# Two transformer layers on one core: work between the layers moved into layer 0's last slots and into the expert loop

### Which function is being tuned?

```python
    x = L0_attn_hidden_states
    xn = _layernorm(x, axis=-1)
    s = _L0_attn_ref(xn, ...)          # conv, 16 heads of 64, softmax in chunks of 64 keys
    g = _silu(_L0_ffn_ref(xn, ...))    # top-1 of 8 experts by the mean of 128 tokens
    x = x + s * g
    xn = _layernorm(x, axis=-1)
    s = _L1_attn_ref(xn, ...)          # causal, 8 heads of 64
    g = _silu(_L1_ffn_ref(xn, ...))
    x = x + s * g

def _L1_ffn_ref(hidden_states, router_w, router_b, w1, b1, w2, b2):   # E = 16, K = 4, width 256
    logits = hidden_states @ router_w + router_b
    probs = jax.nn.softmax(logits, axis=-1)
    topw, topi = jax.lax.top_k(probs, K)
    topw = topw / jnp.sum(topw, axis=-1, keepdims=True)
    combine = jnp.sum(jax.nn.one_hot(topi, E, dtype=hidden_states.dtype) * topw[..., None], axis=2)
    def body(acc, expert):
        w1e, b1e, w2e, b2e, ce = expert
        hmid = jax.nn.gelu(x @ w1e + b1e, approximate=False)
        return (acc + (hmid @ w2e + b2e) * ce[:, None], None)
    out, _ = jax.lax.scan(body, jnp.zeros_like(x), (w1, b1, w2, b2, c.T))
```

### Which lines change?

- Norm: sums, centring, variance of batches 0 to 2 run on VectorE in layer 0's slots (h modulo 32 = 4, 6, 8 of the next batch), their squares on ScalarE, their scaling and turning at h = SLOTS. Batch 3 is normed, turned and routed inside the first 16 experts.
- Expert weights: loaded in four groups of 4 experts, the load starting when all but the last pair of heads has its products (before: once all of x was turned). ScalarE casts them by groups; the lesser halves move from VectorE to GpSimd, as do those of x.
- Routing: 24 tiles (batches 0 to 2) at h = SLOTS + 1, 8 tiles (batch 3) in the expert loop.
- Bias: the shares of four tiles are turned into 16-row pieces and multiplied by the second bias inside the expert loop, one of eight rounds per chunk, in place of eight rounds ahead of it.
- The expert loop is written out for all 128 experts on every engine; its first two products up are issued at h = SLOTS + 3. Several buffers change places (`ring`, `v1`, `rt`, `top8`, `carry`).

The core of the diff:

```diff
...
-        share = spare[:, 2 * S:2 * S + BANK].rearrange("p (t e) -> p t e", e=E1)
-        carry = spare[:, 2 * S + BANK:3 * S].rearrange("p (t e) -> p t e", e=E1)
+        share, carry = [att_t[i][:, 4:8, :].rearrange("p a c -> p (a c)").rearrange("p (t e) -> p t e", e=E1) for i in range(2)]
         acc = spare[:, 3 * S:3 * S + BANK].rearrange("p (t c) -> p t c", c=C)
-        top8 = spare[:, 3 * S + BANK:3 * S + BANK + NT * 8].rearrange("p (t e) -> p t e", e=8)
+        top8 = wk_dup[:].rearrange("p k c -> p (k c)")[:, 0:NT * 8].rearrange("p (t e) -> p t e", e=8)
 
...
+        GROUPS = 4
+        PER = E1 // GROUPS
+        small = flat1[:, 0:E1 * F1].bitcast(F16)
+        whole_chunks = row_chunks[:].rearrange("p j q -> p (j q)").bitcast(F16)
+
+        def lesser_group(which, g):
+
+            n = 2 * g + which
+            return whole_chunks if n == 0 else small[:, (n - 1) * PER * F1:n * PER * F1]
+
+        def lesser(which, e):
+
+            return lesser_group(which, e // PER)[:, e % PER * F1:(e % PER + 1) * F1]
+
...
+        def normed_x(L, b):
+
+            return xn[:, b * T:(b + 1) * T, :] if L == 0 else turned_x[b]
...
+            return 6 if L and u // W1B == B - 1 else u % 2
...
-            sp.wait_ge(x_ready, B * 2)
+            sp.wait_ge(pv_psum, (SLOTS // 2 - 1) * U)
+            for g in range(GROUPS):
+                some = slice(g * PER, (g + 1) * PER)
+                sp.dma_start(up_w[:, some, :], w1_1[some].rearrange("e c f -> c e f")).then_inc(experts1_loaded[g], 16)
+                for f in range(F1 // P):
+                    sp.dma_start(down_w[:, some, f, :],
+                                 w2_1[some, f * P:(f + 1) * P, :].rearrange("e p c -> p e c")).then_inc(experts1_loaded[g], 16)
+            sp.wait_ge(share_ready, 2)
             sp.dma_start(pos2[0:D, :], pos_t).then_inc(pos_loaded, 16)
             sp.dma_start(pos2[D:P, :], pos_t).then_inc(pos_loaded, 16)
-
-            sp.wait_ge(xt_psum, 2 * B * W1B)
-            sp.dma_start(up_w, w1_1.rearrange("e c f -> c e f")).then_inc(experts_loaded, 16)
-            for f in range(F1 // P):
...
+            chain(pool_step, nc.gpsimd.memset(carry[:], 1.0), pool, step)
+            nc.gpsimd.memset(carry[:, :, 0:1], 0.0).then_inc(masks_ready, 1)
...
+            def smaller_x(b):
+
+                pool.wait_ge(x_hi_ready, b + 1)
+                nc.gpsimd.tensor_tensor(x_lo[:, b * S:(b + 1) * S], xnt[:, b, 1:S + 1], x_hi[:, b * S:(b + 1) * S],
+                                        ALU.subtract).then_inc(x_lo_ready, 1)
+
+            def smaller_weights(g):
+
+                some = slice(g * PER, (g + 1) * PER)
+                for which, (whole, leading) in enumerate(((up_w, up_hi), (down_w.rearrange("p e f c -> p e (f c)"),
+                                                                         down_hi.rearrange("p e f c -> p e (f c)")))):
+                    n = 2 * g + which
+                    pool.wait_ge(w_hi_ready, n + 1)
+                    if n:
+                        pool.wait_ge(w_lo_ready, n)
+                    else:
+                        pool.wait_ge(zb_psum, SLOTS)
+                    nc.gpsimd.tensor_tensor(lesser_group(which, g).rearrange("p (e f) -> p e f", e=PER), whole[:, some, :],
+                                            leading[:, some, :], ALU.subtract).then_inc(w_lo_ready, 1)
+
+            smaller_x(0)
+            for g in range(GROUPS):
+                smaller_weights(g)
+            for b in range(1, B):
+                smaller_x(b)
...
+            def leading_x(b):
+
+                act.wait_ge(xt_copied, B * W1B + (b + 1) * W1B)
+                nc.scalar.copy(x_hi[:, b * S:(b + 1) * S], xnt[:, b, 1:S + 1]).then_inc(x_hi_ready, 1)
+
+            def leading_weights(which, g):
+
+                some = slice(g * PER, (g + 1) * PER)
+                act.wait_ge(experts1_loaded[g], 16 * 3)
+                if which and g >= GROUPS // 2:
+                    act.wait_ge(var_ready, 2 * B)
+                whole, half = ((up_w, up_hi), (down_w, down_hi))[which]
+                nc.scalar.copy(half[:, some], whole[:, some]).then_inc(w_hi_ready, 1)
...
+            def bias_sums(u):
+
+                act.wait_ge(ct_psum, u + 1)
+                if u:
+                    act.wait_ge(b2_psum, u)
+                nc.scalar.copy(att_t[0][0:E1, 0:4, :].rearrange("p a b -> p (a b)"), ps[0:E1, 7, :]).then_inc(ct_ready, 1)
+                act.wait_ge(b2_psum, u + 1)
+                nc.scalar.copy(gate1[:, 4 * u:4 * u + 4, :].rearrange("p a b -> p (a b)"), ps[:, 6, :]).then_inc(b2_ready, 1)
+
...
+            def at_expert(n):
+
+                middle(n)
+                if n == 1:
+                    square(1, B - 1)
+                if n == 2:
+                    bias_sums(0)
+                if n == 4:
+                    root(1, B - 1)
+                    leading_weights(1, 2)
+                    leading_weights(0, 3)
+                if n == 5:
+                    leading_weights(1, 3)
+                if n == 7:
+                    copy_x(1, B - 1)
+                    leading_x(B - 1)
+                if n == 11:
+                    routing_exp(1)
+                if n == 14:
+                    bias_sums(1)
+                if n >= E1 and n % E1 == 3 and n // E1 + 1 < NT // 4:
+                    bias_sums(n // E1 + 1)
+
             for h in range(-11, SLOTS + 4):
...
+                if h > 2 * NH and h % (2 * NH) == 7:
+                    square(1, h // (2 * NH) - 1)
+                if h == SLOTS:
+                    for b in range(B - 1):
+                        root(1, b)
...
+                if h == SLOTS:
+                    for b in range(B - 1):
+                        copy_x(1, b)
+                    leading_x(0)
+                    leading_weights(0, 0)
+                    leading_weights(1, 0)
+                    leading_weights(0, 1)
+                    leading_weights(1, 1)
+                if h == SLOTS + 1:
+                    leading_x(1)
+                    routing_exp(0)
+                    leading_x(2)
+                    leading_weights(0, 2)
+
+            for e in range(NT // 4 * E1):
+                at_expert(e)
...
+            def shift_logits(i):
+
+                some = slice(0, NT - T) if i == 0 else slice(NT - T, NT)
+                n = some.stop - some.start
+                dve.wait_ge(logits_psum, 3 if i == 0 else 4)
+                dve.wait_ge(pos_loaded, 16 * 5)
+                dve.wait_ge(q_psum, SLOTS // 2)
+                dve.wait_ge(v_psum, B * NKV)
+                dve.wait_ge(k_psum, B * NKV * W1B)
+                logits = ps[:, 7, :].rearrange("p (t e) -> p t e", e=E1)[:, some, :]
+                rb = br1_sb[:].unsqueeze(1).to_broadcast([P, n, E1])
+                row = stat[:, 0, some]
+                do(nc.vector.tensor_tensor(rt[0][:, some, :], logits, rb, ALU.add))
+                do(nc.vector.tensor_reduce(row, rt[0][:, some, :], AX, ALU.max))
...
+            def share_out(i):
+
+                some = slice(0, NT - T) if i == 0 else slice(NT - T, NT)
+                n = some.stop - some.start
+                part = [w[:, some, :] for w in rt]
+                total, inverse, above = stat[:, 1, some], stat[:, 2, some], stat[:, 3, some]
+                dve.wait_ge(r_exp, i + 1)
+                do(nc.vector.tensor_reduce(total, part[1], AX, ALU.add))
...
+                do(nc.vector.tensor_tensor(part[2], part[1], wide(inverse, E1), ALU.mult))
+                for t in range(some.start, some.stop):
+                    last = nc.vector.max(top8[:, t, :], rt[2][:, t, :])
+                do(last)
...
+                if h == SLOTS:
+                    rescale(1, 0)
+                    rescale(1, 1)
...
+                if h == SLOTS:
+                    rescale(1, 2)
...
+                if 2 * NH < h < SLOTS:
+                    if h % (2 * NH) == 4:
+                        mean(1, h // (2 * NH) - 1)
+                    if h % (2 * NH) == 6:
+                        centre(1, h // (2 * NH) - 1)
+                    if h % (2 * NH) == 8:
+                        variance(1, h // (2 * NH) - 1)
+                if h == SLOTS + 1:
+                    shift_logits(0)
+                    share_out(0)
...
+            def add_expert(n):
+
+                k, e = n // E1, n % E1
+                dve.wait_ge(down_psum, n + 1)
+                dve.wait_ge(share_ready, 2 if k >= (B - 1) * W1B else 1)
+                if e == 0 and k:
+                    dve.wait_ge(b2_ready, k + 1)
+                for t in range(4):
+                    i = n * 4 + t
+                    whole, part = gate1[:, k * 4 + t, :], ps[:, 4 + e % 2, t * C:(t + 1) * C]
+                    weight = share[:, k * 4 + t, e:e + 1]
+                    if i >= 4:
+                        dve.wait_ge(acc_ready, i - 3)
+                    if n == 0:
```

(189 more changed lines are left out.)

193 lines of the change are left out of this document (63 added, 130 removed).

### What did one profiled run look like?

One profiled execution on the slowest core, in us unless ns is written; L12 is line 12 of the kernel. 1 busy time (PEld: TensorE's weight loads), 2 busy tenths in 40 slices (PEclk: granted clock), 3 DMA queues, 4 the chain that ended last, 5 costly groups with the idle time before them and its releaser, 6 DMA issues.

```text
span 2733.8 us, 46531 instructions
## 1 busy us (share of the span) xinstructions
PE 2547.8 (93%) x15572; PEld 1185.2 (43%) x15572; DVE 2211.5 (81%) x2559; ACT 1800.1 (66%) x3519; POOL 1634.4 (60%) x1411
## 2 busy tenths in 40 slices
PE   6899999999999999999999966999997989898987
PEld 3334444444444444444443325777762334343433
DVE  6388998989998989989889964888884777777775
ACT  5566666666666666666666634888884666656663
POOL 1288988888988889888888940000000554555455
PEclk9999999999999999999999985999996999999999
DMA  4000000000000000000000002000000000000000
GB/s 97 0 1 1 1 1 1 1 1 1 1 1 1 1 1 1 1 1 1 1 1 1 1 8 62 1 0 0 0 1 0 1 1 9 1 9 1 9 1 9
DMA packets 25880, 15.87 MB, mean 6 GB/s; under 512 B 8393, under 2 KB 23769, under 8 KB 25689
## 3 DMA queue, kind: packets, MB, share of 16 engines
q1 hardware_dynamic: 25688, 13.43, 1.9%
HBM read 11.33 MB, written 2.10 MB: 5 GB/s over the span
## 4 chain that ended last, share of the span: by engine, by line
PE 82%; DVE 8%; ACT 5%; issue 4%; POOL 1%; DMA 0%; SPq 0%; ACTq 0%; DVEq 0%; POOLq 0%
PE ps L1389 17%; PE ps L1354 8%; PE ps L1355 7%; PE ps L1331 6%; PE ps L1377 4%; PE ps L1652 4%; PE ps L1317 2%; PE ps L1544 2%; PE ps L1546 2%; PE ps L1545 2%; PE ps L1530 2%; PE ps L1532 2%; PE ps L1531 2%; PE ps L1406 2%; DVE negm L1112 2%
## 5 line engine op out<-in xcount | busy, mean ns | idle before, releaser
L414 POOL TENSOR_TENSOR att_t<-att_t,big 128x512 f32<-128x512 f32 x768 | 986.4, 1284 | 119.4 <-ACT big L601 10.0
L601 ACT ACTIVATE big<-ps 128x512 f32<-128x512 f32 x1024 | 556.0, 595 | 294.4 <-PE ps L1355 291.3
L881 DVE TENSOR_REDUCE negm<-ps 128x16 f32<-128x1024 f32 x512 | 617.4, 1206 | 37.5 <-PE ps L1332 36.4
L895 DVE TENSOR_TENSOR big<-big,ps 128x1024 f32<-128x1024 f32 x512 | 610.5, 1214 | 31.0 <-PE ps L1377 30.2
L1389 PE MATMUL ps<-big 128*64 128x512 f32 x2048 | 496.9, 606 | 1.4 <-DVE big L895 1.4
L1354 PE MATMUL ps<-qhi,kst 128*128 128x512 f16 x1024 | 392.8, 384 | 5.7 <-ACT big L601 4.8
L1355 PE MATMUL ps<-q,kst 128*128 128x512 f16 x1024 | 390.1, 381 | 0.0
L455 POOL TENSOR_TENSOR att_t<-att_t,big 128x512 f32<-128x512 f32 (+3 forms) x256 | 232.5, 933 | 168.7 <-ACT big L741 167.6
L741 ACT ACTIVATE big<-ps 128x512 f32<-128x512 f32 (+3 forms) x384 | 178.6, 490 | 171.7 <-PE ps L1639 100.7
L1112 DVE TENSOR_REDUCE negm<-ps 128x1 f32<-128x128 f32 (+7 forms) x256 | 189.6, 753 | 81.5 <-PE ps L1615 77.1
L437 POOL MEMSET wq_dup<- 128x64 f32 x1 | 0.2, 151 | 423.5 <-DVE big L1069 423.5
(11 more groups left out here) (233 smaller groups left out, 4771.4 us busy)
## 6 DMA issues: line engine op xcount, KB each, us to landing
x_sb<-in_L_attn_hidden_states SPq DMA_DIRECT2D x4, 512.0 KB, 4.8
big<-in_L_ffn_W SPq DMA_DIRECT2D x8, 256.0 KB, 2.9
big<-in_L_ffn_w SPq DMA_DIRECT2D x1, 2048.0 KB, 9.5
out_x<-x_sb SPq DMA_DIRECT2D x4, 512.0 KB, 3.3
big<-in_L_attn_Wqkv SPq DMA_DIRECT2D x1, 768.0 KB, 7.8
big<-in_L_attn_w_q SPq DMA_DIRECT2D x1, 512.0 KB, 5.5
big<-in_L_attn_w_o SPq DMA_DIRECT2D x1, 512.0 KB, 6.3
vcur<-in_positions SPq DMA_DIRECT2D x2, 256.0 KB, 3.7
```

Of the source, the lines that this page charges most:

```text
L414: last = nc.gpsimd.tensor_tensor(w, e[:, 0] if u == 1 else w, e[:, u], ALU.add)
L601: nc.scalar.activation(weights_of(h)[:, u, :], ps[:, 2 + u % 2, :], ACT.Exp).then_inc(e_ready, 1)
L881: nc.vector.tensor_reduce(negm[h % 2][:, t, 0:16], s_ps.rearrange("p (u c r) -> p c u r", u=U, c=NCH), mybir.AxisListType.XY, ALU.max, neg ...
L895: nc.vector.tensor_tensor(e, e, ps[:, 5, :].unsqueeze(1).to_broadcast([P, 2, BANK]), ALU.mult).then_inc(p_ready, 1)
```

### How fast was the old version?

| | |
|---|---|
| time, median of 3 runs | 2735.19 us (2734.91 to 2736.3) |
| the profiled execution: its own time, its span | 2735.75 us, 2733.8 us |
| mean granted TensorE clock | 0.97 |
| TensorE (PE) busy | 2547.8 us, 93% |
| VectorE (DVE) busy | 2211.5 us, 81% |
| ScalarE (ACT) busy | 1800.1 us, 66% |
| GpSimd (POOL) busy | 1634.4 us, 60% |
| chain that ended last: PE, DVE, ACT, issue | 82%, 8%, 5%, 4% |

### What was expected?

TensorE was taken to bound the expert loop and a serial chain the gap between layers. 2735 us - 76 (gap) + 18 (bias sums) + 8 (first 16 experts) + 3 (layer 0) = 2688 us, range 2668 to 2708.

### What happened to the run time?

New time over old: 0.9961, so close to no change.

The changed kernel takes 2724.06 us (median, 2720.47 to 2725.27) against 2734.58 us of the kernel before in the same comparison: a ratio of 0.9961, 95% interval 0.9948 to 0.9973, so 10.5 us faster where 47 us were forecast. The profiled execution of the changed kernel, at 2720.47 us, is the fastest of its runs, so that the two traces differ by 15.2 us of span.

What follows compares the result with a forecast made beforehand.

Steps and rivals of the forecast that it cites:

- What bounds the stage: Expert loop: TensorE full, 50 of 50 us at clock 1.00; between the layers: no engine full, a serial chain.
- The gain ahead of the loop: Between the layers: norm and routing put where VectorE idles take 76 us off the 84 us before the first split.
- Layer 0: Statistics and squares inside layer 0, whose TensorE is full, cost about 3 us.
- The overlap: End of layer 0: routing of 24 tiles partly fits VectorE's 8.67 us idle; x finished near 1631, first split about 1632.
- Bias rounds: Expert loop: eight bias sums interrupt a full TensorE, estimated at 2.2 us each at full clock, 18 us in all.
- The first 16 experts: Batch 3's norm, routing and weight casts add about 12 us each to VectorE and ScalarE, slack 6 us: 8 us lost.
- The rival of the prediction: Written-out expert loop: instruction fetching holds it up by 20%, 67 us; with bias stalls about 2750 us; chance of slower 0.03.

### Why was the prediction wrong?

**The main cause.** The time fell by 10.5 us only because the expert loop grew by 54.4 us (333.5 to 387.9 between the casts of its first and last expert), against 67.5 us won ahead of it. TensorE, busy 333.0 of 333.5 us before, was busy 353.3 of 387.9 us: 20.3 of the 54.4 us are its added work, and 34.1 us are added waits. Most of these waits come from the order of the pieces. In the steady loop ScalarE stood 3.27 us in front of a copy whose input TensorE had yet to make, with the next expert's products complete behind it. With six bias rounds taken apart, so that each copy comes one expert later, the kernel took 2706.25 us, and 16 experts 43.79 us instead of 46.13, with TensorE busy for all of them. With every piece put behind its feeder it took 2698.19 us, and the loop 366.8 us, at the same instructions on every engine: TensorE's idle time fell from 34.6 to 11.2 us, so that order alone took away 23.4 of the 34.1 us of added waits and, TensorE being busy 2.4 us longer for the same work, 21.1 of the 54.4 us.

**What bounds the stage, said to be TensorE in the loop and a serial chain in the gap: right.** The loop before had TensorE busy 50 of 50 us at full clock and the gap was a chain through VectorE; the expert step is still 2.63 us where nothing is put in.

**The gain ahead of the loop: right in mechanism but for one overlap, 76 us forecast less 3 for layer 0, 67.5 measured.** Two terms missed. Layer 0: three batches' statistics on VectorE, with the squares on ScalarE, were put at 3 us. By the last reciprocal of chunk sums (1607.73 before, 1613.73 after) layer 0 ends 6.0 us later, and 7.65 us counted from its third slot, where the changed kernel was 1.65 us ahead: 2.1 us at each of the three batches' norm, and 1.3 us more in front of the last reciprocal. VectorE was busy 361 of 400 us there and TensorE 399; that the pieces of 1.2 us found no gap is the likely reason, not a tested one. The overlap: the routing of 24 tiles was to start in the 8.67 us in which VectorE idled before the last gated product, so that x would be finished near 1631. The logits reached VectorE only at 1626.4, behind 5.83 us of idle time, its 13.3 us of routing came after them, and x was finished at 1640.95. On the way to the logits 32 matmuls took 6.49 us, the granted clock being 0.50 from 1621 to 1630 us; in the kernel with batch 3's turning and routing moved, the same 32 took about 3.7 us.

**Bias rounds: the term that missed the most in the steady loop.** A round was costed as its own work at full clock, 2.2 us, 18 us for eight. It cost 3.97 us per 16 experts: 1.63 us are left when it is taken apart, near the 1.75 us of TensorE's own work, and 2.34 us are ScalarE's wait and what followed from it. The price of a round was taken from a stretch where nobody else wanted the engines; among the experts what counts is where each engine's part stands in its program. The Trainium skill, on the page "PSUM — Partial Sum Buffer", section "Engine vs sequencer instructions", says that the queues of ScalarE, VectorE and GpSimd are strict FIFO. The trace agrees: the Gelu that was ready did not pass the copy, in 3.27 us.

**The first 16 experts: the step that failed outright.** They were put 8 us and two bias rounds over 42, by comparing 12 us of added work with 6 us of slack. The added work was about right (VectorE 48.9 instead of 35.2 us busy, ScalarE 49.6 instead of 36.8), but the group took 70.3 us, 28.3 more, with no engine busy beyond 50 us. A comparison of busy time with slack holds only if the work may be done at any moment. Here batch 3's norm, turning and routing is a chain through three engines with two banks of each kind between them: from one expert to the next it took 8.21 us where ScalarE waited for the centring, 9.99 where it waited for the turning, 9.08 where it waited for the shifted logits. Moved 48 experts on, the turning and routing took 16 us there; done in a row ahead of the loop, all of batch 3 put the first cast 17.6 us later and saved 16.7 us in the loop (2722.85 us in all). Putting the chain among the experts in that order hid little of it, by the runs at most some 5 us. Without batch 3 the group took 55.7 us: 14.5 of the 28.3 us are that chain, the other 13.7 the first two bias rounds and three weight casts.

**The rival of the prediction: did not occur.** The loop written out for 128 experts was to be held up by fetching instructions. An expert without an insertion takes 2.63 us in both kernels, so this term is zero. (Its 67 us on top of 2688 would have made 2755 us, not 2750.)

**What stays open.** Of the 54.4 us, 33.3 are left with the better order: TensorE is busy 22.7 us more than before, in part at a lower granted clock, and idle 10.7 us more. Of the idle time 4.3 us are a wait that the new order made itself; ScalarE's table loads around the root and the exponential, 1.28 us each, were left in place. How much a still better order would give was not tried. Why the granted clock stayed low for 10 us at the routing matmuls in one kernel and for 3 to 4 us, later, in another is not settled either, nor why kernels with the same layer 0 lie up to 3 us apart from its first slots on.

### What carries over to other kernels?

Work put into a full pipeline isn't free because the engines have idle time: place each engine's part where its input is already there, which in a loop two buffers deep means one or more steps behind the engine that feeds it, and cost it by the gap it tears between two steps, not by its busy time. When a part waits, look at what stands ready behind it in the same program; that wait, not the work, is the price. If the parts can't be set apart, little is won by it: here the chain cost nearly the same ahead of the loop.

### What did the runs show of the hardware?

VectorE operations with two inputs from SBUF, the large on-chip memory, can be stretched while GpSimd subtracts: the split of a middle took 3.07 us instead of 1.23 with GpSimd busy from 1668.71 to 1673.78, and one with a PSUM input inside that time kept its 1.11 us for four. A comparison of 384 elements took 2.37 us instead of 0.56 in the kernel with batch 3 moved, where GpSimd subtracted from 1621.67 to 1631.17; the one before it, started at 1628.62, kept its 0.56 us:

```profile
1629.21 2.37 DVE L1038 TENSOR_TENSOR hcur_odd<-wt,wk_dup 128x384 f32<-128x384 f32 x1
```

The Trainium skill says this on the page "GPSIMD Engine Reference", section "1. Specifications": the SBUF interfaces are shared, with contention for VectorE instructions with two SBUF inputs. These rows agree, with 3.07 and 2.37 us.

The granted clock can be at its lower level while TensorE is busy all the time: 0.50 (1.2 GHz) from 1621 to 1630 us in the changed kernel, with TensorE busy 9.00 of 9.00 us on routing matmuls of 16 columns and the products behind them, and without a pause since 1617. So a busy share of 100% in the profile does not by itself mean full clock. The fall came in the other kernels too, at other places: in the one with batch 3 moved the clock was still 1.00 up to 1621 us and 0.50 only from 1622 to 1625. What in the work brings it down, these runs don't show; what it cost is 203 instead of 106 ns for a routing matmul and 403 instead of 253 ns for a product.
